# One block for the last output tiles of the scan and the set-up of the projections

## The diff under test

The five weights and the styles are loaded in four of the scan's turns (tiles 0 to 3), into buffers of their own. The scan's block ends with the scan; its buffers are given back there, and a new block holds what was left of the output tiles together with the set-up. In it the seven `x1` tiles of batch 0 that are already stored are loaded ahead of the last scan rows; TensorE does the sums of the squares between output tiles; VectorE splits weights between mixes; the rows of coefficients are inverted behind all else on VectorE but the last addition of `x`; and their round trip through DRAM (`spread_rows`) is issued in this block, ahead of the store of the last `x1` tile. The initial increments of the projections' semaphores move to the scan's first block.

```diff
             def _(sp):
-                start_counts(sp, sems)
+                start_counts(sp, sems + pj.sems)
...
                 for b in range(BATCH):
                     sp_loop(sp, LAG + b, b, 0, b, b > 1, (0, b - 1) if b else None)
+                    pj.load_mat(sp, w, pj.MATS[b])
+                    pj.load_style(sp, b)
+                pj.load_mat(sp, w, pj.MATS[BATCH])
+                pj.load_others(sp)
...
+        loop.close()
+        pj.rest()
+        first, last = TILES - LAG, TILES - 1
+        def out_tile(pe, j):
+            for g in range(2):
+                turn(pe, j, g)
+                for piece in OUT[g * (NM // 2):(g + 1) * (NM // 2)]:
+                    piece_of(pe, None, j, piece)
+        with nc.Block() as block:
+            @block.sync
+            def _(sp):
+                for b in range(BATCH):
+                    j = first + b
+                    load_mixed(sp, j, NQ - 1, b)
+                    if b == 0:
+                        sp.wait_ge(x1_out, START + ((NQ - 2) * BATCH + 1) * 16)
+                        for q in range(NQ - 1):
+                            pj.load_x1(sp, 0, q)
+                    load_y(sp, j, NQ - 1, b, LOOPS)
+                    if b == BATCH - 1:
+                        sp.wait_ge(x1_out, START + (first + 1) * 16)
+                        pj.load_x1(sp, 0, NQ - 1)
+                    store_x1(sp, j - 2)
+                    load_x(sp, j - 1, *((NQ - 1, b - 1) if b else (NQ - 2, BATCH - 1)))
+                store_x1(sp, last - 1)
+                load_x(sp, last, NQ - 1, BATCH - 1)
+                pj.spread_rows(sp)
+                store_x1(sp, last)
+                sp.wait_ge(x1_out, START + TILES * 16)
+            @block.gpsimd
+            def _(pool):
+                for q in range(NQ):
+                    pj.scale_x1(pool, 0, q, True)
+            @block.tensor
+            def _(pe):
+                out_tile(pe, first - 1)
+                out_tile(pe, first)
+                pj.sum_squares(pe, w2, 0)
+                pj.sum_squares(pe, w2, 1)
+                out_tile(pe, first + 1)
+                pj.sum_squares(pe, w2, 2)
+                out_tile(pe, first + 2)
+                pj.sum_squares(pe, w2, 3)
+                pj.sum_squares(pe, w2, 4)
+                out_tile(pe, last)
+            @block.scalar
+            def _(act):
+                pj.square_styles(act)
+                for j in range(first - 1, last):
+                    take_turned(act, j, 0)
+                    take_turned(act, j, 1)
+                    pj.square_mat(act, w, w2, j - first + 1)
+                    take_out(act, j)
+                pj.square_mat(act, w, w2, BATCH)
+                take_turned(act, last, 0)
+                take_turned(act, last, 1)
+                pj.roots(act)
+                pj.root(act, 0)
+                for q in range(NQ):
+                    pj.normalise(act, 0, q)
+                take_out(act, last)
+            @block.vector
+            def _(dve):
+                add_x(dve, nc.vector, first - 2)
+                mix(dve, nc.vector, first)
+                pj.split_mat(dve, w, 0)
+                add_x(dve, nc.vector, first - 1)
+                mix(dve, nc.vector, first + 1)
+                pj.split_mat(dve, w, 1)
+                mix(dve, nc.vector, first + 2)
+                add_x(dve, nc.vector, first)
+                pj.split_mat(dve, w, 2)
+                mix(dve, nc.vector, first + 3)
+                for q in range(0, NQ - 2, 2):
+                    pj.two_stats(dve, 0, q)
+                add_x(dve, nc.vector, first + 1)
+                pj.take_sums(dve)
+                add_x(dve, nc.vector, first + 2)
+                pj.two_stats(dve, 0, NQ - 2)
+                pj.add_eps(dve, 0)
+                pj.invert_columns(dve)
+                pj.invert_std(dve, 0)
+                pj.invert_rows(dve)
+                add_x(dve, nc.vector, last)
```

More of the change, by code:

```diff
@@ L370, in pre_phase, with __init__, sb, pb @@
         return sems
-def scan_phase(nc, I, Xp, Xn, Bp, Pd, Iv, Cm, Y, SG, X1, used_before):
+class Projections:
+    MATS = "qkvwu"
+    def __init__(self, nc, I, X1, WDC, stack):
+        self.nc, self.I, self.X1, self.WDC, self.stack = nc, I, X1, WDC, stack
+        self.sems = []
+        sem = self.sem
+        self.split = sem("split")
+        self.consts = sem("consts")
+        self.styles = sem("styles")
+        self.act_setup = sem("act_setup")
+        self.sums = sem("sums")
+        self.dve_setup = sem("dve_setup")
+        self.rows_in = sem("rows_in")
+        self.row_in = sem("row_in")
+        self.ahead_in = sem("ahead_in")
+        self.x_in = [sem(f"x_in{i}") for i in range(NQ)]
+        self.scaled = sem("scaled")
+        self.stats_ready = sem("stats_ready")
+        self.moments_ready = sem("moments_ready")
+        self.var_ready = sem("var_ready")
+        self.std_ready = sem("std_ready")
+        self.shift_ready = sem("shift_ready")
+        self.xl_ready = sem("xl_ready")
+        self.xl_turned = sem("xl_turned")
+        self.high_ready = sem("high_ready")
+        self.low_ready = sem("low_ready")
+        self.v_products = sem("v_products")
+        self.v_ready = sem("v_ready")
+        self.v_turned = sem("v_turned")
+        self.v_t_ready = sem("v_t_ready")
+        self.skip_ready = sem("skip_ready")
+        self.x2_ready = sem("x2_ready")
+        self.u_scaled = sem("u_scaled")
+        self.qk_products = sem("qk_products")
+        self.qk_copied = sem("qk_copied")
+        self.hi_ready = sem("hi_ready")
+        self.lo_ready = sem("lo_ready")
+        self.v_out = [sem(f"v_out{i}") for i in range(2)]
+        self.x2_out = [sem(f"x2_out{i}") for i in range(2)]
+        self.qk_out = [sem(f"qk_out{i}") for i in range(2)]
+        sb = self.sb
+        self.w_u = sb("w_u", [P, NK, MODEL]); self.ident = sb("ident", [P, P]); self.s1_row = sb("s1_row", [P, MODEL])
+        self.s_col = sb("s_col", [P, 2 * NK, BATCH]); self.ssq = sb("ssq", [P, 2 * NK, BATCH]); self.s2_rows = sb("s2_rows", [BATCH, MODEL])
+    def sb(self, n, s, d=f32):
+        return self.stack.enter_context(self.nc.sbuf_tensor("d_" + n, s, d, side="right"))
+    def pb(self, n, s, d=f32):
+        return self.stack.enter_context(self.nc.psum_tensor("d_" + n, s, d, side="right"))
+    def sem(self, n):
+        self.sems.append(self.stack.enter_context(self.nc.semaphore("d_" + n)))
+        return self.sems[-1]
+    def rest(self):
+        sb, pb = self.sb, self.pb
+        self.w_hi = {j: sb(f"w_{j}_hi", [P, NK, MODEL], f32r) for j in "qkv"}; self.w_lo = {j: sb(f"w_{j}_lo", [P, NK, MODEL], f32r) for j in "qkv"}
+        self.v_rows = sb("v_rows", [P, BATCH, MODEL]); self.u_row = sb("u_row", [P, MODEL])
+        self.qk = sb("qk", [P, 2 * NK * BATCH]); self.qk_col = sb("qk_col", [P, NK * BATCH]); self.idle = sb("idle", [P, 1])
+        self.p_turn = pb("p_turn", [P, MODEL]); self.p_v = pb("p_v", [P, MODEL]); self.p_v_turn = pb("p_v_turn", [P, MODEL]); self.p_skip = pb("p_skip", [P, MODEL])
+        self.x1 = sb("x1", [P, NQ, MODEL]); self.xl = sb("xl", [P, NQ, MODEL])
+        self.stats = sb("stats", [P, NQ, 6]); self.mv = sb("mv", [P, NQ, 2]); self.var_eps = sb("var_eps", [P, NQ]); self.std = sb("std", [P, NQ]); self.inv_std = sb("inv_std", [P, NQ]); self.shift = sb("shift", [P, NQ])
+        self.rows = sb("rows", [BATCH, 3, MODEL])
+    def load_mat(self, sp, w, j):
+        sp.dma_start(w[j][:], self.I[j + "_t"].rearrange("(k p) n -> p k n", p=P)).then_inc(self.consts, 16)
+    def load_style(self, sp, b):
+        sp.dma_start(self.s_col[:, :, b], self.I["t_emb"][b].rearrange("(m p) -> p m", p=P), allow_slow_non_contiguous=True).then_inc(self.styles, 16)
+    def load_rows(self, sp, n):
+        sp.dma_start(self.s1_row[:], self.I["t_emb"][bass.ds(n, 1), 0:MODEL].to_broadcast([P, MODEL])).then_inc(self.row_in, 16)
+        sp.dma_start(self.u_row[:], self.WDC[2, bass.ds(n, 1), :].to_broadcast([P, MODEL])).then_inc(self.row_in, 16)
+    def load_others(self, sp):
+        sp.dma_start(self.s2_rows[:], self.I["t_emb"][:, MODEL:2 * MODEL]).then_inc(self.styles, 16)
+        sp.dma_start(self.ident[:], self.I["ident"]).then_inc(self.styles, 16)
+        sp.dma_start(self.s1_row[:], self.I["t_emb"][0:1, 0:MODEL].to_broadcast([P, MODEL])).then_inc(self.row_in, 16)
+    def spread_rows(self, sp):
+        sp.wait_ge(self.dve_setup, START + 8)
+        sp.dma_start(self.WDC.rearrange("j b n -> b j n"), self.rows[:]).then_inc(self.rows_in, 16)
+        sp.wait_ge(self.rows_in, START + 16)
+        sp.dma_start(self.u_row[:], self.WDC[2, 0:1, :].to_broadcast([P, MODEL])).then_inc(self.row_in, 16)
+        for b in range(BATCH):
+            sp.dma_start(self.v_rows[:, b, :], self.WDC[0, b:b + 1, :].to_broadcast([P, MODEL])).then_inc(self.rows_in, 16)
+    def square_styles(self, act):
+        act.wait_ge(self.styles, START + 16 * (BATCH + 2))
```

(127 more changed lines are left out.)

105 lines of the change are left out of this document (12 added, 93 removed).

## The program it belongs to

```python
# first layer, behind the scan (ys)
y = ys.transpose(1, 0, 2) + D * xn
x = x + y * silu(gate) @ W_out.T            # = x1

# second layer, ahead of its projections
def _dcoef(weight, style):
    return rsqrt(einsum('oi,bi->bo', square(weight), square(style)) + 1e-8)
x = x * s1[:, None, :]
mu = mean(x, -1); var = mean(square(x - mu), -1)
x = (x - mu) * rsqrt(var + 1e-5)
q_dc = _dcoef(q_weight, s1); k_dc = _dcoef(k_weight, s1); v_dc = _dcoef(v_weight, s1)
w_dc = _dcoef(w_weight, s2); u_dc = _dcoef(u_weight, s2)
q = (x @ q_weight.T) * q_dc                 # k alike
v = (x @ v_weight.T) * v_dc * s2            # skip = v
...
```

## Where the time went without the edit

| what | us |
|---|---|
| median of three runs (range) | 3304.58 (3299.5 to 3305.18) |
| the profiled execution: time, span | 3292.41, 3290.4 |
| load of the last scan rows (`b_y`, line 482) for tile 28: issued | 1718.25 |
| store of the last `x1` tile issued (line 488) | 1772.07 |
| first instruction of the set-up block (line 828) | 1777.18 |
| first instruction of the projections' block (line 908) | 1841.13 |

### One profiled run, no edit

One profiled execution on the slowest core, in us unless ns is written; L12 is line 12 of the kernel. 1 busy time (PEld: TensorE's weight loads), 2 busy tenths in 40 slices (PEclk: granted clock), 3 DMA queues, 4 the chain that ended last, 5 costly groups with the idle time before them and its releaser, 6 DMA issues. The chain is left out here.

```text
span 3290.4 us, 55593 instructions
## 1 busy us (share of the span) xinstructions
PE 2982.5 (91%) x20298; PEld 1411.0 (43%) x20298; DVE 2189.8 (67%) x3124; ACT 1125.0 (34%) x1944; POOL 1138.7 (35%) x464
## 2 busy tenths in 40 slices
PE   7879876399999999999996699997999999999999
PEld 3545545134444444444443467665333333333334
DVE  3767665388989898888983343334677777777724
ACT  3555453011111111111111222121566666666630
POOL 0111111012333333434322111100566777777740
PEclk9888785678999999999997899998899999999999
DMA  2333324535656555555545244335433443435255
GB/s 67 115 112 128 106 85 158 145 84 123 154 145 150 145 146 150 145 151 150 153 122 181 72 154 150 121 132 173 101 96 96 102 122 92 126 91 133 87 178 175
DMA packets 248698, 420.82 MB, mean 128 GB/s; under 512 B 51880, under 2 KB 118056, under 8 KB 242168
## 3 DMA queue, kind: packets, MB, share of 16 engines
q1 hardware_dynamic: 169784, 334.22, 33.3%
q10 hardware_dynamic: 78784, 84.96, 11.2%
HBM read 257.82 MB, written 160.98 MB: 127 GB/s over the span
## 5 line engine op out<-in xcount | busy, mean ns | idle before, releaser
L491 DVE CUSTOM_DVE_ANT_0 b_h<-b_h,b_bx,b_bounds_all 128x256 f32<-128x256 f32 x2048 | 965.4, 535 | 132.9 <-PE b_bx L604 132.7
L1220 DVE TENSOR_REDUCE e_half_max<-ef_banks 128x4 f32<-128x2048 f32 x256 | 586.2, 2293 | 236.9 <-PE ef_banks L1173 236.9
L1363 POOL TENSOR_TENSOR e_pair_sum<-e_probs 128x2048 f32<-128x2048 f32 x128 | 585.7, 4576 | 268.5 <-PE ef_banks L1212 215.2
L1332 ACT ACTIVATE e_probs<-ef_banks 128x512 f32<-128x512 f32 x1024 | 555.8, 595 | 313.4 <-PE ef_banks L1187 313.4
L1187 PE MATMUL ef_banks<-e_qs,e_ks 97*128 97x512 f32 x1024 | 383.7, 454 | 3.9 <-DVE e_half_max L1220 3.6
L614 PE MATMUL b_y_psum<-b_h,b_c_weights 128*32 128x128 f32 x8224 | 340.1, 285 | 4.1 <-ACT b_y_stage L654 4.1
L604 PE MATMUL b_bx<-b_x_moving,b_b_weights 24*128 24x512 f32 x1024 | 263.7, 510 | 54.8 <-DMA b_x_moving<-xn_parts 43.7
L654 ACT COPY b_y_stage<-b_y_psum 128x128 f32<-128x128 f32 x256 | 67.9, 265 | 717.6 <-PE b_y_psum L614 714.4
L525 PE MATMUL b_gate<-b_w_gate,b_x_tile 128*128 128x512 f32 x512 | 300.6, 670 | 3.8 <-DMA b_w_gate<-in_w_in_t_dram 3.8
L1187 PEld LDWEIGHTS ef_banks<-e_qs,e_ks 97*128 97x128 f32 x1024 | 155.5, 190 | 332.5 <-ACT e_probs L1332 310.6
L534 PE MATMUL b_p_out<-b_w_out,b_yg_t 128*128 128x512 f32 x512 | 279.1, 637 | 10.3 <-ACT b_yg_t L547 10.3
(11 more groups left out here) (183 smaller groups left out, 3261.0 us busy)
## 6 DMA issues: line engine op xcount, KB each, us to landing
b_x_moving<-xn_parts SPq DMA_DIRECT2D x256, 128.0 KB
e_ks<-qk_parts ACTq DMA_DIRECT2D x42, 512.0 KB, 4.7
e_qs<-qk_parts ACTq DMA_DIRECT2D x84, 256.0 KB, 3.4
xn_full<-a_xn SPq DMA_DIRECT2D x32, 512.0 KB, 2.6
xn_parts<-a_hi SPq DMA_DIRECT2D x64, 256.0 KB, 2.4
xn_parts<-a_lo SPq DMA_DIRECT2D x64, 256.0 KB, 2.4
b_x_moving<-xn_parts SPq DMA_DIRECT2D x256, 64.0 KB
silu_gate<-b_sg ACTq DMA_DIRECT2D x64, 256.0 KB, 4.0
```

The lines of the kernel that those rows point to most:

```text
L491: return nc.vector._custom_dve(bass.dve_ops.TENSOR_ADD_SAT, **operands)
L1220: nc.vector.tensor_reduce(out=half_max[:, u // UNITS % 2, :, r // NH, r % NH], in_=(banks[:, u % 2 * GROUP:(u % 2 + 1) * GROUP] if u < FIR ...
L1332: nc.scalar.activation(probs[:, g % 4, h, :], p_exp[h % 2], ACT.Exp).then_inc(exps, 1)
L1363: nc.gpsimd.tensor_tensor(out=pair_sum[:, t % 2], in0=probs[:, (2 * t) % 4], in1=probs[:, (2 * t + 1) % 4], op=ALU.add).then_inc(paired, 1)
```

## Expected

A chain of latencies, mostly TensorE's, bounds scan end to projections: 1733 plus 31 and 18 gives 1782, then 1802, then 1813, 28 us earlier; about 2 more gained, 3 lost. Forecast 3278 us, range 3262 to 3293.

## Measured

New time over old: 0.994, so faster.

| kernel | median us (range, runs) | ratio to before, 95% interval |
|---|---|---|
| before | 3304.58 (3298.27 to 3306.79, 5) | |
| changed | 3283.89 (3274.06 to 3289.85, 5) | 0.994 [0.9918, 0.9961] |

The changed kernel is 20.7 us faster, which is 0.6% (13 to 27 us by the interval). The two profiled executions are only 2.9 us apart (spans of 3290.4 and 3287.5 us), and the profile of before is an execution faster than any of the timed ones of before. So the traces are compared by stretches, cut at four points: the first product of weights on GpSimd in the scan, the issue of the scan's last store of rows, the first transpose of the projections, and the end.

What follows compares the result with a forecast made beforehand.

Steps and rivals of the forecast that it cites:

- TensorE's program becomes the chain: New block after the scan: from tile 28's mix TensorE is the chain, since the next mix can't write before its transposes.
- mix of tile 28 ends at: Start of the new chain: waits for scan rows behind seven x1 tiles, 3.3 MB or 12 us, ending near 1733, not 1725.
- output tiles 28, 29, 30: On TensorE in the new block: 10.3 us for each output tile, 31 us for the three.
- sums of squares: On TensorE between output tiles: 7 us for q and k, 3.6 for each of three more, together 18.
- roots and small reciprocals: Behind the transposes of tile 31: 4 us.
- reciprocal of the rows, product: Late in the new block: the 9.7 us reciprocal of the rows with its product takes 10.4 us, ending at 1802.
- write, spreading, last store, block end: End of the new block: writing and spreading the rows and storing the last x1 behind them cost about 10 us.
- projections start at: End of the chain: the projections start near 1813, 28 us earlier than before.
- 7 us for q and k ... the clock should be full here: Sums of q and k on TensorE: 7 us at full clock, where half clock would take 13.8.
- the weights' loads in the scan would hide: In the scan: loading the weights' 5 MB there should hide, so they are there from the set-up's start.
- 3 us would be lost to the increments in the scan's first block: In the scan's first block: the semaphore increments lose 3 us.
- the projections would gain 2 us since the spread rows are there: In the projections: about 2 us more gained, since the spread rows no longer arrive late.

## Afterwards

### Why the prediction was right, and where its sizes were off

The prediction was a gain, 3278 us in a range of 3262 to 3293; measured are 3283.9. **The cause**, shown by the two variants that do one half of the change each: before, the set-up ran alone behind the output tiles (69 of the 126.4 us between the end of the scan and the projections), and its sums waited for five loads of 1 MB that were issued one after the other. With the weights loaded early but the set-up still behind the tiles, the 126.4 us became 112.6; with the set-up laid over the tiles but the weights loaded there, 109.9; with both, 104.9. About 3 us of each of the three gains are only moved: the increments of the semaphores, now ahead of the scan.

The parts of that time say what each half does. Before, they were 57.0 us for the output tiles, 19.3 until the sums started, 26.0 of sums, and 24.2 from there to the projections. With the weights early, the 19.3 became 4.5 and the others stayed. With both halves, tiles and sums together take 78.5 us (19.0 to the first transposes of tile 28, then 59.5 of TensorE) in place of 57.0 + 19.3 + 26.0, and the end 26.4. The halves don't add up (13.9 and 16.5 make 21.5 together), because each takes away the wait ahead of the sums. The overlap also gives the end a new order, with the normalisation beside the long reciprocal and the spreading of the rows ahead of the last store. No run changes that alone; but the end was 24.2 us before and 26.4 with it, so the gain doesn't come from there.

- **That TensorE's program becomes the chain: right.** It was said that no mix can end before the transposes of the tile before it, so tiles and sums add up on TensorE. In the changed kernel VectorE waited 11.1 us for them in one mix, and with the sums cut to a quarter of their terms, from 21.2 to 5.8 us, the 104.9 us fell by 10.8.
- **The sizes along that chain.** With the changed kernel's times moved back by the 20.8 us that its scan ended later:

| step | predicted | measured |
|---|---|---|
| mix of tile 28 ends at | 1733 | 1734.0 |
| output tiles 28, 29, 30 | 31 | 9.84 + 12.89 + 9.84 = 32.6 |
| sums of squares | 18 | 10.4 + 3 x 3.6 = 21.2, and 0.9 of wait |
| transposes of tile 31 | 6 | 6.1 |
| roots and small reciprocals | 4 | 3.7 |
| reciprocal of the rows, product | 10.4 | 10.4 |
| write, spreading, last store, block end | 10 | 11.6 |
| projections start at | 1813 | 1820.0 |

  The measured steps add up to 0.5 us more than 1820.0, since neighbours overlap on TensorE; the predicted ones add up to 1812.4.
- **That tile 28's mix waits for 3.3 MB of loads, 12 us, and ends at 1733: right.** The loads ahead of it began at 1739.59 and its scan rows were taken in at 1751.27, 11.7 us later. The place of these rows in the queue is the smaller part: with them ahead of the seven `x1` tiles they came 2.5 us earlier.
- **The mis-sized term: "7 us for q and k ... the clock should be full here".** They took 10.4 us, and tile 29 behind them 12.9 us where tiles 28 and 30 took 9.8. That is 3.4 and 3.1 us lost to the lower clock. Beside the predicted terms the sums were 3.4 us too long and tile 29 2.6 (12.9 for 10.3), together 6.0 of the 7 us by which the chain ended late. The mix, the wait ahead of the last sum and the round trip of the rows added 1.0, 0.9 and 1.6; tiles 28 and 30, at 9.8 for 10.3, took 1.0 off. The view by windows of the changed kernel shows the clock there:

```profile
1762.00:1766.00 4.00, 4.00 (x21) 2.56 (x19) 3.93 (x4) 1.39 (x2) 0.00 (x0) 1.00 0.36 115
1766.00:1770.00 4.00, 4.00 (x30) 4.00 (x29) 1.47 (x1) 0.00 (x0) 0.00 (x0) 0.77 0.81 309
1770.00:1774.00 4.00, 4.00 (x21) 4.00 (x20) 2.45 (x2) 0.00 (x0) 0.00 (x0) 0.50 0.05 21
1774.00:1778.00 4.00, 3.33 (x11) 2.32 (x11) 0.00 (x0) 0.58 (x1) 0.00 (x0) 0.50 0.00 0
1778.00:1782.00 4.00, 4.00 (x6) 1.49 (x5) 0.00 (x0) 0.00 (x0) 0.00 (x0) 0.52 0.00 0
1782.00:1786.00 4.00, 3.33 (x12) 1.60 (x11) 2.23 (x3) 2.40 (x2) 0.00 (x0) 1.00 0.01 2
```

  The sums began at full clock (1.00), and it fell to 0.50 in their middle, while the trace has TensorE busy for all 4.00 of 4.00 us; it came back only when tile 29's first product had run at half speed (6.31 us, not 3.70). The Trainium skill says on the page "TensorE: Matmul & The Clock Gate", in the section "What's actually happening", that the clock knows two states, 1.2 and 2.4 GHz, by how busy the engine has been recently. The rows agree on the two levels (0.77 and 0.52 are means over a change), but they show the fall while the trace has the engine busy throughout, and there the rows decide.
- **That the weights' loads in the scan would hide: right.** From the eighth of the scan's 64 groups of stores, ahead of the first of these loads, to the last group it took 942.9 us before, in the changed kernel, in the variant that keeps the early loads alone and in the one that has none of them (and 943.5 in one other variant, the most of six profiles).
- **That 3 us would be lost to the increments in the scan's first block: right,** 3.0 us measured.
- **That the projections would gain 2 us since the spread rows are there: the size came out, the reason is shown in part at most.** From the first transpose to the end it took 2.2 us less. The first v product on VectorE starts 8.0 us behind the first transpose and not 9.4, which is 1.4 us of it. But the variant with the early loads alone, which still spreads the rows late, took 1445.5 us there, less than the changed kernel's 1446.7; and one reading of before, 1448.9, is all there is to compare with.
- **The total.** 21.5 us of the stretch and 2.2 behind it, less 3.0 ahead of it, are 20.7, the difference of the medians; that close a match is luck, since the interval alone is 13 to 27 us wide. Predicted were 28, 2 and 3: the first was 6.5 us too large, and that is nearly all of the miss.

### What to carry to other kernels

When two stages are laid over each other, list each engine's own program in the new block and add it up. The sum on the engine that both stages use is the least that the overlapped part can take (here 59.5 of the 104.9 us; the rest is the wait ahead of it and the reciprocals and the round trip behind it), and loading early as well then gave little more (5.0 us of 21.5). Two ways of hiding the same wait don't add. Compare profiles by stretches cut at the same instructions, not by their spans, when a gain is of the size by which two executions of one kernel differ.

### What was not expected of the hardware

- The granted clock fell from 1.00 to 0.50 in the middle of a run of 64 passes of 4 columns, with no idle time of TensorE in the trace. These passes are not what it takes: with 16 in place of 64 the product behind them still ran partly at half clock (5.40 us for 3.70), and in the kernel before one product of an output tile did, with no sum near it and a granted clock of 0.50 from 1762 to 1764. Why it fell is open.

```profile
1760.50 5.39 PE L534 MATMUL b_p_out<-b_w_out,b_yg_t 128*128 128x512 f32 x8 [1.11 <-ACT b_yg_t L547]
```

- VectorE's operations can be slower while GpSimd multiplies. In the changed kernel the last operation of tile 28's mix took 2.17 us beside GpSimd's seven products and 1.23 us for tile 29 without them, while the one ahead of it, also beside them, took only 1.37; the cast of q took 2.29 us, that of k 1.22. The Trainium skill's page "SBUF — State Buffer" has in its section "SBUF: two separate sides" that the two engines share a pair of ports, which one holds for a whole instruction. The rows fit that in so far as ScalarE's squares kept their 1.91 us at the same time; what an instruction waits for inside they don't show.
- The pre-computation, the same code in all kernels, took 564.9 us in one profile and 567.4 to 569.6 in five others, and the scan 1098.5 to 1111.8 us in six profiles.
